# Stores, reloads, maxima and exponentials moved between places in the queues of a fused cross-attention and FP4 feed-forward block

## The edit

Where things stand in the queues is changed; the arithmetic is the same.

- SyncE: the four row tiles of chunk i - 1 were stored after all stacking transfers of chunk i + 1, and the whole of xr was reloaded once all four stores had landed. Now each store stands at a place of its own: tiles 0 and 1 among the stacking transfers of qh, tiles 2 and 3 behind them, and xr is reloaded in two halves, each with its own semaphore.
- The first chunk's low rows are stacked by ScalarE's queue instead of SyncE's; there, the projection's output q_out(1, 0) now stands behind the scaling of Wo and bo.
- The V product is made in two halves; the second is made and scaled after the first chunk's maxima.
- The raw down weights lie in the late columns of gate_up, are loaded one chunk later in four transfers, and their maxima are taken in chunks 1 and 2 instead of 0 and 1; a part of the gate maxima moves from ahead of chunk 0 into it, and its up maxima move behind.
- VectorE: the layer-norm moments and statistics of chunks 3 and later move behind the low part of the maxima (nl) in whole or in part. ScalarE: in each chunk the last weight unit's magnitude comes behind the first four exponentials; the third piece of q_out comes ahead of the third piece of the output's high part (the same on GpSimd). At the passage to the feed-forward part the magnitude and high part of the first tile come after 8 and 12 exponentials instead of 12 and 16, and its scales one place earlier.

```diff
@@ SyncE
+        LATE = F // 4
+        dn_raw = gate_up[:].rearrange("p a t n -> p (a t n)").bitcast(f32).rearrange(
+            "p (t s n) -> p t s n", t=KT, s=4)[:, :, :, LATE:2 * LATE]
...
+                def residual(i, n):
                     if i >= 1:
-                        sp.wait_ge(s["x1_out"], 16 * TC * i)
-                    sp.dma_start(xr[:], xchunk(x_rows, row_of(i))).then_inc(s["xr_in"], 16)
+                        sp.wait_ge(x1_out[n], 32 * i)
+                    else:
+                        sp.wait_ge(s["v_ps"], 2)
+                    sp.dma_start(xr[:, 2 * n:2 * n + 2, :], xchunk(x_rows, row_of(i))[:, 2 * n:2 * n + 2, :]
+                                 ).then_inc(xr_in[n], 16)
...
+                    if not w.down and (w.tile + 1) * P > 2 * LATE and w.col == 0:
+                        sp.wait_ge(s["wred_d"], KT)
...
-                    if i == 2:
-                        sp.wait_ge(s["wred_d"], KT)
...
-                def store(i):
-                    for t in range(TC):
-                        row = row_of(i, t)
-                        sp.wait_ge(s["x1_ok"], TC * i + t + 1)
-                        sp.dma_start(x1_rows[row:row + P, :], xr[:, t, :]).then_inc(s["x1_out"], 16)
+                def store(i, t):
+                    row = row_of(i, t)
+                    sp.wait_ge(s["x1_ok"], TC * i + t + 1)
+                    sp.dma_start(x1_rows[row:row + P, :], xr[:, t, :]).then_inc(x1_out[t // 2], 16)
...
                     if i < last:
-                        stack_q(i + 1)
+                        sp.wait_ge(s["qh_ok"], KT * (i + 2))
+                        stack_rows(i + 1, 0, qh)
+                        if i >= 1:
+                            store(i - 1, 0)
+                        stack_rows(i + 1, 2, qh)
+                        if i >= 1:
+                            store(i - 1, 1)
+                        stack_zero(i + 1)
+                        sp.wait_ge(s["ql_ok"], KT * (i + 2))
+                        stack_rows(i + 1, 1, ql)
...
                     if i >= 1:
-                        store(i - 1)
-                    residual(i)
+                        store(i - 1, 2)
+                    residual(i, 0)
+                    if i >= 1:
+                        store(i - 1, 3)
+                    residual(i, 1)
@@ GpSimd
+                    q_low(i + 1, 2)
                     if i >= 1:
                         o_low(i - 1, 2)
                         o_low(i - 1, 3)
                     for w in before[5:]:
                         unit_low(w)
-                    q_low(i + 1, 2)
                     q_low(i + 1, 3)
@@ TensorE
                         if i == 0:
-                            pe.wait_ge(s["mx_rd"], 3)
-                            v_product()
+                            v_product(0)
                             pe.wait_ge(s["ks_dma"], 16 * 3 * G)
...
                     max_transposed(i)
+                    if i == 0:
+                        v_product(1)
@@ ScalarE
-                        q_out(i + 1, 0)
                         if i == 0:
+                            act.wait_ge(s["ql_ok"], KT)
+                            for g in range(G):
+                                act.dma_start(qs[0][DK:2 * DK, g:H:G, :], ql[DK * g:DK * g + DK, :, :]).then_inc(qs_dma[0], 16)
                             act.wait_ge(s["fac_ok"], 4)
                             a.activation(woh[:], wo_raw, ACT.Copy, scale=cwo).then_inc(s["wsplit_h"], 1)
...
-                            act.wait_ge(s["v_ps"], 1)
-                            for b in range(B):
-                                a.activation(v[b][:], bank[6 + b][:], ACT.Copy, scale=cv).then_inc(s["vs_ok"], 1)
+                        q_out(i + 1, 0)
+                        if i == 0:
+                            v_scaled(0)
...
+                        q_out(i + 1, 2)
                         if i >= 1:
                             o_high(i - 1, 2)
                             o_high(i - 1, 3)
                         for w in before[5:]:
                             unit_high(w)
-                        q_out(i + 1, 2)
...
+                    if i == 0:
+                        v_scaled(1)
...
+                    for w in here[:-1]:
+                        unit_magnitude(i, w)
                     for n in range(H):
...
+                        if n == 3:
+                            for w in here[-1:]:
+                                unit_magnitude(i, w)
-                        if i >= last - 1 and n == 11:
+                        if i >= last - 1 and n == 7:
                             act.wait_ge(s["x1_ok"], TC * (i - 1) + 3)
                             tiles.magnitude(act, 0, i - last + 1, i - last + 1, 0)
-                    if i >= last - 1:
+                        if i >= last - 1 and n == 11:
                             act.wait_ge(w_tr[1], ...)
                             tiles.high(act, 0, i - last + 1, i - last + 1)
@@ VectorE
                         moments(2)
                         stats(2)
-                        up_maxima(0, 5)
+                        gate_maxima(5, FT)
...
                     for hg in range(HG):
                         o_raw(i, hg)
-                        if i == 0 and hg == 0:
-                            up_maxima(5, FT)
-                        if 1 <= i <= last - 2 and hg == 0:
-                            unit_scales(i + 1)
-                        if i + 2 <= last and hg == 1:
-                            normalise(i + 2)
+                        if i == 0:
+                            if hg == 0:
+                                up_maxima(0, 5)
+                            if hg == 1:
+                                up_maxima(5, FT)
+                            if hg == 2:
+                                normalise(2)
+                            if hg == 3:
+                                gate_up_maximum()
+                        if i == 1:
+                            if hg == 0:
+                                moments(3)
+                            if hg == 1:
+                                stats(3)
+                                unit_scales(2)
+                            if hg == 2:
+                                normalise(3)
+                            if hg == 3:
+                                down_maxima(1)
...
+                        if i == 2 and hg >= 2:
+                            down_maxima(hg)
...
                 gate_maxima(0, 5)
-                gate_maxima(5, FT)
                 for i in range(NCH):
                     body(i)
```

More of the change, by code:

```diff
@@ L176, in gated_block @@
         qs_dma = [sem(f"qs_dma{p}") for p in range(2)]
+        x1_out = [sem(f"x1_out{n}") for n in range(2)]
+        xr_in = [sem(f"xr_in{n}") for n in range(2)]
         w_in = [sem(f"w_in{n}") for n in range(6)]
@@ L359, in attended @@
                 def attended():
-                    store(last)
+                    for t in range(TC):
+                        store(last, t)
                 def before_load(i):
                     tile = i * P
[L364 to L367, removed]
+                    for n in range(2):
+                        if tile == row_of(last - 1):
+                            sp.wait_ge(x1_out[n], 32 * last)
+                        if tile == row_of(last):
+                            sp.wait_ge(x1_out[n], 32 * NCH)
                 rows.sync(sp, attended, before_load)
@@ L483, in body @@
                         unit_scaled(w)
-                    if i + 2 <= last:
+                    if i >= 2 and i + 2 <= last:
                         norm_stats(i + 2)
-                    else:
+                    if i == last - 1:
                         tiles.rstd(pool, 0, 0)
@@ L713, in attend, with v_product @@
                     m.then_inc(s["d_ps"], 1)
[L715 to L718, removed]
-                    for b in range(B):
[L720 to L723, removed]
+                def v_product(b):
+                    if b == 0:
+                        pe.wait_ge(s["ld_v"], 32)
+                        pe.wait_ge(s["kf_ok"], 1)
+                    else:
+                        pe.wait_ge(s["mx_rd"], 3)
+                    for c in range(CT):
+                        mm(bank[6 + b][:], ctx_t[:, c, b * LKV:(b + 1) * LKV], wv_raw[:, c, :], start=c == 0, stop=False)
+                    mm(bank[6 + b][:], ones[0:1, :], bv_b[0:1, :], start=False, stop=True).then_inc(s["v_ps"], 1)
                 def body(i):
@@ L950, in body @@
                         a.activation(pr[:, n % 8, :], bank[2 + n % 4][:], ACT.Exp, scale=cexp).then_inc(s["exp_ok"], 1)
-                        if i >= last - 1 and n == 11:
+                        if n == 3:
+                            for w in here[-1:]:
+                                unit_magnitude(i, w)
+                        if i >= last - 1 and n == 7:
                             act.wait_ge(s["x1_ok"], TC * (i - 1) + 3)
```

(28 more changed lines are left out.)

117 lines of the change are left out of this document (55 added, 62 removed).

## The computation

```python
qh = (q @ Wq + bq)...; kh = (k @ Wk + bk)...; vh = (v @ Wv + bv)...
attn = softmax(qh kh^T * scale)
out  = (attn vh) @ Wo + bo
...
def fp4_quant_dequant(x):                      # blocks of 16 along the last dim
    scale = maximum(max(abs(xb)) / 6.0, 1e-12)
    xn = xb / scale
    return GRID[searchsorted(MID, abs(xn))] * sign(xn) * scale
def fp4_linear(x, w):
    return einsum('bsk,nk->bsn', fp4_quant_dequant(x), fp4_quant_dequant(w))
gate = fp4_linear(x, w_gate); y = fp4_linear(x, w_up)      # 1408 x 512 each
x = x + tanh(g_ffn) * fp4_linear(silu(gate) * y, w_down)   # 512 x 1408
```

## The kernel as it stood

| what | value |
|---|---|
| runs of the kernel | 1096.25, 1099.61, 1100.50 us |
| the profiled execution: its own time, its span | 1096.63 us, 1094.8 us |
| TensorE (PE) busy | 1032.8 us, 94% of the span |
| VectorE (DVE) busy | 931.3 us, 85% |
| GpSimd (POOL) busy | 564.4 us, 52% |
| ScalarE (ACT) busy | 448.2 us, 41% |
| granted TensorE clock, mean | 0.983 |
| share of the chain that ended last: PE, DVE, DMA, POOL | 70%, 11%, 6%, 4% |

### Its profile

The page is one execution under the profiler, slowest core; times in us unless marked ns, Lnnn a source line. Parts: engine busy times, 40 slices in busy tenths (PEclk is TensorE's granted clock), DMA queues, the critical chain, the costliest instruction groups (busy, mean ns, idle before and its releaser), DMA issues.

```text
span 1094.8 us, 18494 instructions
## 1 busy us (share of the span) xinstructions
PE 1032.8 (94%) x6384; PEld 512.9 (47%) x6384; DVE 931.3 (85%) x1988; ACT 448.2 (41%) x744; POOL 564.4 (52%) x590
## 2 busy tenths in 40 slices
PE   5979889998897998999999999999999999999997
PEld 3435445454453554444444444444444444444443
DVE  6978998797887659999989989998988999899863
ACT  3464656556655352333333333333333333333331
POOL 3275686796875443543544454354435444543532
PEclk8989999999999899999999999999999999999998
DMA  8953667676768544343343333334333332423342
GB/s 287 298 169 105 171 163 191 170 177 189 172 164 199 139 155 113 81 86 93 75 90 77 81 92 74 93 75 91 71 87 84 81 93 72 93 66 92 74 82 46
DMA packets 227676, 131.77 MB, mean 120 GB/s; under 512 B 178845, under 2 KB 193961, under 8 KB 227370
## 3 DMA queue, kind: packets, MB, share of 16 engines
q1 hardware_dynamic: 224048, 124.56, 45.4%
q10 hardware_dynamic: 3578, 6.56, 1.9%
HBM read 57.42 MB, written 19.66 MB: 70 GB/s over the span
## 4 chain that ended last, share of the span: by engine, by line
PE 70%; DVE 11%; DMA 6%; POOL 4%; SPq 3%; issue 3%; ACT 2%; ACTq 0%; DVEq 0%; POOLq 0%
PE bank L1604 40%; PE bank L1645 20%; PE bank L610 3%; DVE nm L1030 2%; DMA xr<-in_x_dram 1%; POOL xr L432 1%; PE bank L704 1%; PE bank L676 1%; DVE w_unit L1097 1%; PE bank L690 1%; DVE xr L1040 1%; DMA x_after_attention<-xr 1%; SPq L253 1%; PE bank L710 1%; PE bank L589 1%
## 5 line engine op out<-in xcount | busy, mean ns | idle before, releaser
L1604 PE MATMUL bank<-gate_up,qf 128*128 128x512 f16 (+1 forms) x2304 | 466.1, 362 | 3.2 <-DMA qf<-xhl 3.2
L1604 PEld LDWEIGHTS bank<-gate_up,qf 128*128 128x128 f16 x2304 | 225.2, 98 | 235.3 <-issue 5.3
L1645 PE MATMUL bank<-down_w,h_across 128*128 128x512 f16 x1056 | 235.2, 381 | 6.9 <-DMA h_across<-h_parts 4.8
L1562 POOL TENSOR_TENSOR h<-h,hsn 128x512 f32<-128x512 f32 (+1 forms) x96 | 93.2, 985 | 142.9 <-DVE hsn L1779 142.9
L1645 PEld LDWEIGHTS bank<-down_w,h_across 128*128 128x128 f16 x1056 | 103.6, 98 | 130.3 <-issue 8.0
L1692 ACT ACTIVATE bank<-h 128x512 f32<-128x512 f32 (+1 forms) x96 | 54.3, 566 | 231.2 <-DVE h L1750 231.2
L1570 POOL TENSOR_TENSOR h_parts<-h,h_parts 128x512 f16<-128x512 f32 (+1 forms) x96 | 101.8, 1074 | 0.0
L1030 DVE TENSOR_REDUCE nm<-bank 128x4 f32<-128x512 f32 x128 | 83.4, 685 | 20.2 <-PE bank L629 19.9
L1683 ACT CAST h_parts<-h 128x512 f16<-128x512 f32 (+1 forms) x96 | 55.9, 583 | 102.0 <-POOL h L1562 102.0
L676 PE MATMUL bank<-woh,ohl 128*128 128x512 f16 x256 | 82.0, 384 | 13.7 <-DVE xr L1040 8.4
L1400 POOL TENSOR_TENSOR xc<-xc,xs 128x512 f32<-128x512 f32 x32 | 33.9, 1058 | 108.8 <-DVE xc L1395 108.8
(11 more groups left out here) (182 smaller groups left out, 1616.3 us busy)
## 6 DMA issues: line engine op xcount, KB each, us to landing
qs<-qh SPq DMA_DIRECT2D x64, 128.0 KB
xr<-in_x_dram SPq DMA_DIRECT2D x8, 1024.0 KB, 5.2
x_after_attention<-xr SPq DMA_DIRECT2D x32, 256.0 KB, 2.8
xc<-x_after_attention SPq DMA_DIRECT2D x32, 256.0 KB, 2.9
yr<-x_after_attention SPq DMA_DIRECT2D x32, 256.0 KB, 3.0
out_dram<-yr SPq DMA_DIRECT2D x32, 256.0 KB, 2.0
xc<-in_x_dram SPq DMA_DIRECT2D x6, 1024.0 KB, 5.2
qs<-ql SPq DMA_DIRECT2D x32, 128.0 KB
```

The source lines that it names most:

```text
L1562: g.tensor_tensor(blocks(hb[p][:, a:b]), blocks(hb[p][:, a:b]), per_block(hsn[:, a // BLK:b // BLK], WIDE[c] // BLK), ALU.mult).then_inc(s ...
L1604: m = nc.tensor.matmul(bank[banks_of(i, c)[half]][:, 0:WIDE[c]], xt[:, a, :], w[:, kt, col:col + WIDE[c]], start=k == 0, stop=k == 3 * KT - 1)
L1645: m = mm(bank[7][:], across(ft, h), w[:, ft, :], start=ft == 0 and n == 0, stop=ft == FT - 1 and n == 2)
```

## On the chip

About level: a run takes 0.47% less time than it did.

The changed kernel takes 1093.13 us (median of 18 runs, 1091.33 to 1096.99), against 1097.94 us for the kernel before in the same session: a ratio of 0.9953, 95% interval 0.9940 to 0.9966. That is 4.8 us less, where 10 us less were forecast.

What follows compares the result with a forecast made beforehand. TensorE, busy for 94% of the span, was taken to bound the kernel. The terms 4 - 1 + 6 + 2.5 gave 11.5 us off, cut to 10 for gaps reopening elsewhere: 1089.5 us, 1080 to 1100 in 8 of 10 cases.

Steps and rivals of the forecast that it cites:

- The 4 us in chunk 0: Chunk 0, TensorE's 4.6 us wait for the maxima's low rows: stacking on two queues, with Wo work during the transfer, saves 4 us.
- The 1 us back: Chunk 0: VectorE has more maxima ahead of normalise(2), one piece of which took 3.26 us on the chain; costs 1 us.
- The 6 us in chunks 1 to 6: Chunks 1 to 6: xr's reload (5.03 us) starts in halves and earlier; with late statistics and magnitudes, 6 us off in all.
- late statistics: Chunks 1 to 6: said to be on the chain, with late magnitudes and xr's reload; no size of their own.
- most of this ends as slack: Chunks 1 to 6: TensorE's own waits are small, 5.2 us in six for qf, so most savings end as slack elsewhere.
- 1 us per chunk: Chunks 1 to 6: the saving taken for each chunk, 6 us in all.
- The 2.5 us at the passage: Passage to feed-forward, 4.7 us idle in 350 to 375 us: first tile's magnitude and high part four exponentials earlier, 2.5 us off.
- nothing behind the passage is touched: After the passage to the feed-forward part, at about 430 us: the change touches nothing, so only attention gaps can be won.
- The way to the other side: Held-back VectorE copies cost 3 us in each of chunks 0-2, stores 1 us per chunk: 1106 us; slower by over 0.5%: 0.12.

## Looking back

### Why the prediction was wrong in size, and where it was right

The change was forecast at 10 us less, from four terms: 4 us won in chunk 0, 1 us lost there, 6 us won in chunks 1 to 6, 2.5 us won at the passage to the feed-forward part. It measured 4.8 us less (ratio 0.9953, 0.9940 to 0.9966).

**Main cause of the gain.** In the second half of chunk 1 the chain of waits runs through VectorE, apart from one step of 1.1 us on GpSimd and one of 0.6 us on ScalarE, up to VectorE's third copy of the attention output, which TensorE's last heads wait for. The change takes work off that chain: one of the down maxima (1.5 us), the normalisation of chunk 3's rows (1.8 us) and the low part of the maxima (0.6 us). The chain in the kernel before (start, length, what; L1113 are down maxima, L1017 is the normalisation, L1045 a copy):

```profile
98.68 2.39 DVE nm L1030 x4
101.07 2.38 DVE st L994 x4
104.00 0.58 DVE nl L1147
112.50 1.52 DVE w_maxima L1113
119.31 1.53 DVE w_maxima L1113
124.11 1.82 DVE xc L1017 x4
125.93 0.61 DVE probs_out L1045
126.58 1.06 PE bank L704 x8
```

and in the kernel after:

```profile
102.92 2.39 DVE nm L1065 x4
118.89 1.52 DVE w_maxima L1148
121.01 2.38 DVE st L1029 x4
126.61 0.60 DVE probs_out L1080
127.22 1.83 DVE xc L1052 x4
```

From the last reduction of the score maxima (nm) to the end of the third copy it took 25.5 us before and 21.9 us after, and chunk 1 went from 46.2 to 42.7 us. The statistics (st) are still on the chain, in another place. The third down maximum and the total of all (2.1 us from 126.45 us on) stood behind the third copy before, so TensorE didn't wait for them in chunk 1. (In another kernel with the same code there TensorE's clock fell, the chain ran through TensorE from 122 us on, and chunk 1 took 47.6 us.)

What the down maxima are worth is shown. With only their move (and that of the load of the raw down weights) made in the kernel before, the chain was 1.5 us shorter, chunk 1 took 44.7 us, and the kernel took 2.5 us less (1096.43 against 1098.91 us, ratio 0.9978, 0.9958 to 0.9998). With the down maxima put back into chunk 1 of the changed kernel, chunk 1 was 1.5 us longer again, chunk 2 was 3.6 us longer, as one more of them and their total then stood ahead of the low parts of chunk 3's rows, and the whole gain went (1099.60 us, ratio 1.0005). So about half of the gain is this move, with a wide interval (0.2 to 4.6 us). What the normalisation and the low part of the maxima give is read from the chain alone; no run undid them.

The other half shows in the stretch from chunk 7's transposes to the first down product: 122.5 us before, 116.5 us after, and 118.0 to 119.9 us in seven variants of the changed kernel. Of this, 1.5 us is the order behind the last maxima. Another 1.8 to 4.6 us lie between these transposes and the transposed maxima of chunk 6 (20.2, 21.9 and 23.0 us in three kernels without the whole change, 18.4 us with it). TensorE waits there for the low part of the softmax sums from GpSimd (0.7, 2.5 and 2.5 us) and for a piece of Q (0.5 to 1.1 us), and for neither in the changed kernel. With the third piece of Q late again this part took 19.7 us. What is left between the two parts scatters (46.4 to 49.2 us without the change, 45.9 to 48.5 us with it). No single edit that was undone brings the rest back, and it stays open which of them together make it.

**The 4 us in chunk 0: the step that failed.** The forecast took the last stacking transfer and ScalarE's work on Wo as a chain of issue times, which a second queue and another order would shorten. The stack waits for the DMA engines instead: from 20 to 52 us of the kernel after they are busy without a pause (share 1.05 and 1.10), with the raw gate and up weights (2.8 MB each) among the transfers. From the stack's first issue to the first product that needs it took 11.5, 11.8 and 13.1 us in three kernels with one queue and 11.3 to 13.0 us in seven with two: the second queue won nothing. With the load of the up weights issued behind the stack it took 9.8 us, and the kernel took 1090.02 us (ratio 0.9907, 0.9880 to 0.9935): most of the gain that was forecast for the chunk was there, behind another edit. The Trainium skill has a rule for this in "DMA: Bandwidth & Descriptors", "Issuing engines are not separate DMA queues": transfers started by different engines run on the same 16 DMA engines, and starting them from several only saves the time that it takes to start them. The 11.3 to 13.0 us from two queues against 11.5 to 13.1 us from one agree with it.

The V product in halves made it no better. Half of it left the gap ahead of the maxima products, where TensorE then sat idle for 3.5 us and ran its next products at the lower of its two clock levels (0.63 us each instead of 0.38) until 57.4 us; the half filled the gap ahead of the scores, a wait for the low rows of the maxima, which was 4.6 us before and 1.8 us after. With the product whole again the gaps were 0.9 and 4.5 us, the slow products lasted 3.2 us, and the kernel took 1092.62 us (ratio 0.9932, 0.9907 to 0.9956), no clear difference from 0.9953.

**The 1 us back: right in size.** The forecast charged it to more maxima ahead of the normalisation of chunk 2's rows. They hold back VectorE's third copy of the attention output, for which TensorE waits 1.0 us. With their old order that wait was gone and chunk 0 took 33.0 us instead of 33.3 to 35.0 us in six kernels with the new one. In all, chunk 0 lost 1 to 3 us (32.0 and 32.8 us without the change) where a net gain of 3 us was forecast: this is most of what lacks to 10 us.

**The 6 us in chunks 1 to 6: wrong as spread.** What was won there came from chunk 1, 3.5 to 4.9 us, of which chunk 2 gave some back (44.0 us before, 45.4 us after), and for a reason that the forecast didn't have (above; the "late statistics" that it named stay on the chain); chunks 3 to 5 took 133.7 us before and 133.2 us after. The forecast also took TensorE's waits there as the 5.2 us for the third piece of Q alone, where from 75 to 330 us it waited another 6.6 us for the exponentials and 6.2 us for the residual add. The reload of xr lay on the chain of waits, but with slack: with all four stores and the reload put back behind the stacking transfers the kernel took 1093.56 us (ratio 0.9938), like the changed one. The other two edits ended waits too, without a gain in the time. The third piece of q, placed early, ends 5.2 us of waits for qf and shortens the first half of a chunk from 19.3 to 18.4 us; placed late again, the kernel took 1093.58 us (ratio 0.9956) all the same. Exponentials ahead of the last magnitude end the waits for them (6.6 to 1.1 us from 75 to 330 us) and bring waits for the unit's rounding (none to 5.0 us); the other way round the kernel took 1093.55 us (ratio 0.9932). The forecast's remark that most of this ends as slack was right, and its 1 us per chunk didn't follow from it.

**The 2.5 us at the passage: right in direction, too large for its cause.** The gap from 350 to 375 us shrank (20.32 to 22.52 us busy, and 22.0 to 23.5 us in seven variants of the changed kernel). But the reordered passage alone on the kernel before gave 1.5 us in the trace (53.8 to 52.3 us from the last transposed maxima to the first down product) and nothing clear in the time (ratio 0.9996, 0.9979 to 1.0014). The forecast said that nothing behind the passage is touched; the order of the first feed-forward tile is, but from the first down product to the end it took 666.1 us before and 665.9 us after.

**The way to the other side** named VectorE's copies held back in chunks 0 to 2 and stores that delay the stack: the first happened at about 1 us in each of chunks 0 and 1, and in chunk 1 more than that was won elsewhere; the second did not show.

### What to carry to other kernels

An entry on the chain of waits isn't yet a price: ask what comes next when it goes, and whether the engine behind it is busy without a gap. Where the chain stays on one engine, as on VectorE in chunk 1, work moved off it shortens the stretch in full (one maximum of 1.5 us, 1.5 us of the chunk), but only if it stood ahead of the instruction that the bounding engine waits for, and only if its new place is free; elsewhere three edits only changed the name of the wait. A transfer that lands long after its issue is to be read beside the DMA share: at a share of 1 the way to speed it up is to issue something else later, not to issue it from elsewhere.

### What the runs showed of the hardware

The first product that needs the 1.5 MB stack started 5.3 to 6.6 us after the stack's last issue in seven kernels with the weight loads before it, and 3.7 us after in the one with the 2.8 MB of up weights behind it. After 3.5 us of idle time TensorE ran at the lower clock level, and for 6 us took 0.63 us for a product that takes 0.38 us at the full clock; with the V product whole, the lower level followed 0.9 us of idle time too, for 3.2 us. The start of a launch varied more than the edits here did: the first maxima product started anywhere from 49.1 to 53.5 us in five kernels with the same code up to there, so single profiles were compared by stretches and not by their end.
